# Attention scores on one core: stacked bfloat16 parts in place of float32, and the causal mask added by VectorE

**Trace summary.** One profiled execution on the slowest core, in us unless ns is written; L12 is line 12 of the kernel. 1 busy time (PEld: TensorE's weight loads), 2 busy tenths in 40 slices (PEclk: granted clock), 3 DMA queues, 4 the chain that ended last, 5 costly groups with the idle time before them and its releaser, 6 DMA issues.

```text
span 1311.9 us, 29447 instructions
## 1 busy us (share of the span) xinstructions
PE 1098.3 (84%) x11041; PEld 877.3 (67%) x11041; DVE 669.6 (51%) x2097; ACT 639.5 (49%) x1377; POOL 569.8 (43%) x708
## 2 busy tenths in 40 slices
PE   1787997999999999998899999999999988766560
PEld 0555664677677877777777877777777876665560
DVE  4445554646256754576356754576256734430303
ACT  0133332566556654665556655655556647433330
POOL 1022336323546454553545445554545454443405
PEclk8598888899999998999999988999999989887685
DMA  5085012464545545463444535453544644685561
GB/s 111 5 169 131 10 25 60 152 172 137 152 157 146 160 123 160 136 160 120 133 146 139 167 109 158 150 156 100 160 146 143 197 137 138 184 259 184 170 212 44
DMA packets 116468, 180.98 MB, mean 138 GB/s; under 512 B 12361, under 2 KB 79465, under 8 KB 116329
## 3 DMA queue, kind: packets, MB, share of 16 engines
q1 hardware_dynamic: 108136, 162.32, 42.9%
q0 software_dynamic: 8192, 16.79, 4.2%
HBM read 145.10 MB, written 38.68 MB: 140 GB/s over the span
## 4 chain that ended last, share of the span: by engine, by line
PE 57%; DVE 15%; ACT 7%; another core or an unknown queue 6%; DMA 6%; issue 5%; POOL 3%; SPq 1%; POOLq 0%; DVEq 0%; ACTq 0%
PE ps_ring L537 9%; PE ps_ring L546 9%; PE ps_quad L409 6%; PE ps_quad L443 4%; PE ps_quad L417 4%; PE ps_quad L439 4%; PE ps_ring L456 4%; DVE part_max L748 4%; ACT act L654 3%; PE ps_quad L413 2%; PE ps_ring L471 2%; DMA query_key_parts<-qk 2%; POOL picked L1030 2%; DMA picked<-sorted_outputs,place 2%
## 5 line engine op out<-in xcount | busy, mean ns | idle before, releaser
L748 DVE TENSOR_REDUCE part_max<-ps_quad 128x6 f32<-128x768 f32 x256 | 233.3, 953 | 219.8 <-PE ps_quad L417 159.7
L618 ACT ACTIVATE probs<-ps_quad 128x768 f32<-128x768 f32 x256 | 196.0, 809 | 212.8 <-PE ps_quad L443 207.8
L654 ACT ACTIVATE act<-ps_ring,weights 128x128 f32<-128x128 f32 x736 | 204.5, 380 | 174.9 <-PE ps_ring L537 84.2
L972 POOL TENSOR_SCALAR_AFFINE_SELECT probs<-probs 128x512 f32<-128x512 f32 x256 | 162.4, 646 | 268.6 <-ACT probs L618 264.9
L546 PE MATMUL ps_ring<-weights,act 128*128 128x128 f32 x1472 | 214.3, 293 | 34.7 <-issue 15.8
L546 PEld LDWEIGHTS ps_ring<-weights,act 128*128 128x128 f32 x1472 | 193.0, 204 | 54.6 <-issue 34.7
L537 PE MATMUL ps_ring<-tile_t,weights 128*128 128x128 f32 x1472 | 205.2, 287 | 15.4 <-DVE tile_y L877 8.6
L537 PEld LDWEIGHTS ps_ring<-tile_t,weights 128*128 128x128 f32 x1472 | 185.9, 199 | 31.2 <-issue 24.9
L977 POOL TENSOR_TENSOR rstd<-var_eps,power 128x4 f32<-128x4 f32 x56 | 57.9, 1035 | 273.7 <-DVE var_eps L704 273.7
L1030 POOL DMA_INDIRECT picked<-sorted_outputs,place x128 | 123.8, 967 | 86.6 <-issue 86.4
L409 PE MATMUL ps_quad<-k,q 32*128 32x256 f32 x1024 | 129.5, 472 | 37.6 <-DMA q<-query_key_parts 21.6
(11 more groups left out here) (130 smaller groups left out, 1376.1 us busy)
## 6 DMA issues: line engine op xcount, KB each, us to landing
weights<-expert_weights SPq DMA_DIRECT2D x184, 578.0 KB
tile_rows<-sorted_rows SPq DMA_DIRECT2D x56, 192.0 KB
sorted_outputs<-tile_y SPq DMA_DIRECT2D x56, 192.0 KB
query_key_parts<-qk SPq DMA_DIRECT2D x32, 256.0 KB
k<-query_key_parts SPq DMA_DIRECT2D x64, 64.0 KB
q<-query_key_parts SPq DMA_DIRECT2D x64, 64.0 KB
sorted_rows<-zeros SPq DMA_DIRECT2D x2, 1472.0 KB, 10.7
xs<-in_L_attn_x SPq DMA_DIRECT2D x8, 256.0 KB, 6.4
```

Of the source, the lines that this page charges most:

```text
L618: sc.activation(probs[:, r % PROBS, 2 * a:2 * a + 2, :], ps_quad[:, 2 * a:2 * a + 2, 0:3 * P], ACT.Exp, scale=HD ** -0.5).then_inc(pair_fr ...
L654: ins = sc.activation(act[:, k % ACTS, f, :], bank(use)[:, f * P:(f + 1) * P], ACT.Gelu_apprx_tanh, bias=weights[:, k % WEIGHTS, 2 * F + f ...
L748: dve.tensor_reduce(part_max[:, :, heads, j].rearrange("p c i -> p i c"), ps_quad[:, heads, 0:3 * P].rearrange("p i (c k) -> p i c k", c=3 ...
L972: pool.affine_select(out=both, in_=both, compare_op=ALU.is_ge, fill=0.0, base=0, pattern=[[0, 2], [0, 2], [1, P]], channel_multiplier=-1). ...
```

**Starting point.**

| | before |
|---|---|
| time, median of 3 runs | 1311.48 us (1309.23 to 1312.16) |
| profiled execution, its own time | 1313.65 us |
| span of its profile | 1311.9 us |
| TensorE (PE) busy, matmuls | 1098.3 us, 84% |
| VectorE (DVE) busy | 669.6 us, 51% |
| ScalarE (ACT) busy | 639.5 us, 49% |
| GpSimd (POOL) busy | 569.8 us, 43% |
| chain that ended last | PE 57%, DVE 15%, ACT 7% |

**Reference program.**

```
x = x + 0.5 * block(layernorm(x), weights)
x = x + dilated_attention(layernorm(x))        # rate 4
x = x + 0.5 * block(layernorm(x), weights)

block(x):                                       # 16 heads of 8 features
    q, k, v = split(x @ w_qkv)
    scores  = q k^T / sqrt(8), causal mask
    o       = softmax(scores) v, then @ w_o
    h       = layernorm(x + o) * g1 + b1
    gates   = the top 2 of 8 experts by softmax(h @ wg), renormalised
    moe     = sum over experts: gate * (gelu(h @ w1 + bb1) @ w2 + bb2)
    return layernorm(h + moe) * g2 + b2
```

**Change tried.** Queries and keys are each split into three bfloat16 parts (high, middle, low), and six products of parts are stacked along the contraction, 48 rows of a strip of 64 partitions, so one bfloat16 matmul stands where a float32 matmul stood. The remaining 16 rows of a strip carry the row maxima, each as a high and a low bfloat16 part, which arrive by a DMA. ScalarE and VectorE make the parts; DRAM holds them, and the stacks come back with some parts several times. The mask matmuls are gone: VectorE adds the mask while it copies the two diagonal blocks out of PSUM, and takes their maxima from the copy. The first scores come three halves ahead of their exponents instead of two. Some set-up work moves to other engines or later places, and five buffers of rows are held (KEPT) in place of six.

```diff
+STRIPS = 2
+STRIP = 64
+PAIRS = HEADS // STRIPS
+PRODUCTS = 6
+RUNS = (((0, 2), (2, 3), (5, 1)), ((0, 3), (3, 1), (4, 2)))
+STACK = HD * PRODUCTS
+KEPT = 5
...
-            put(half - 2, "scores_0", ("scores", n, j))
-            put(half - 2, "scores_1", ("scores", n, j + 1))
+            put(half - 3, "scores_0", ("scores", n, j))
+            put(half - 3, "scores_1", ("scores", n, j + 1))
             put(half, "exps_0", ("exps", n, j))
             put(half, "exps_1", ("exps", n, j + 1))
             put(half, "weigh_0", ("weigh", n, j))
             put(half + 1, "weigh_last", ("weigh", n, j + 1))
-        put(2 * n - 1, "misc_3", ("shift", n))
+        put(2 * n - 2, "weigh_0", ("shift", n))
+        put(2 * n - 2, "first_b", ("shift_in", n))
         put(2 * n + 2, "misc_2", ("rows", n, 0), ("rows", n, 1))
 
     for m in range(JOBS):
         first = 4 * m
-        put(first - 5, "misc_2", ("norm", m))
-        put(first - 5, "misc_3", ("norm_apply", m))
-        put(first - 4, "misc_1", ("turn", m))
-        put(first - 4, "misc_2", ("project", m, 1))
-        put(first - 4, "second_c", ("spread", m, 1))
-        put(first - 4, "misc_3", ("project", m, 0))
-        put(first - 4, "end", ("spread", m, 0))
+        put(first - 5, "scores_0", ("norm", m))
+        put(first - 5, "misc_1", ("norm_apply", m))
+        put(first - 5, "misc_2", ("turn", m))
+        put(first - 5, "second_c", ("project", m, 1))
+        put(first - 5, "weigh_0", ("rest", m, 1), ("project", m, 0))
+        put(first - 5, "misc_3", ("middle", m, 1))
+        put(first - 5, "first_b", ("rest", m, 0))
+        put(first - 5, "end", ("middle", m, 0))
+        put(first - 4, "scores_0", ("low", m, 1), ("low", m, 0))
+        put(first - 4, "first_c", ("spread_out", m, 1), ("spread_out", m, 0))
+        put(first - 4, "misc_1", ("spread_in", m, 1))
+        put(first - 4, "weigh_last", ("spread_in", m, 0))
...
-            def spread(m, which):
-                rows = parts[m % 2, which]
-                into = (q4, k4)[which]
-                freed(sp, ("project", m, which))
-                sp.dma_start(rows, qk[:, which, :]).then_inc(parts_out[which], 16)
+                                 zeros.unsqueeze(1).broadcast_to([P, TILES, D])).then_inc(zeroed, 16)
+
+            def spread_out(m, which):
+                sp.wait_ge(split_ready[which], m + 1)
+                for i in range(STRIPS):
+                    sp.dma_start(parts[m % 2, which, i].rearrange("n d j t -> (d j) n t"),
+                                 qk[STRIP * i:STRIP * (i + 1), which, :, :]).then_inc(parts_out[which], 16)
+
+            def spread_in(m, which):
+                into = (q_stack, k_stack)[which]
                 if m >= 2:
-                    if which:
-                        pair_used(sp, ("exps", 2 * m - 3, GROUPS - 1), 1)
-                    else:
-                        freed(sp, ("shift", 2 * m - 3))
-                elif m == 0 and which:
-                    sp.wait_ge(const_dve, CONSTANTS_DVE)
-                    sp.wait_ge(const_pool, CONSTANTS_POOL)
-                sp.wait_ge(parts_out[which], 16 * (m + 1))
-                of_head = rows.rearrange("(j i d) t -> i d j t", j=GROUPS, i=4)
-                for i in range(4):
-                    sp.dma_start(into[32 * i + 4:32 * i + 4 + HD, m % 2, :, :], of_head[i]
-                                 ).then_inc(parts_in[which][m % 2], 16)
+                    pair_used(sp, ("exps", 2 * m - 3, GROUPS - 1), 1)
+                elif which:
+                    sp.wait_ge(keys_set, m + 1)
+                sp.wait_ge(parts_out[which], 16 * STRIPS * (m + 1))
+                for i in range(STRIPS):
+                    for place_of_run, count in RUNS[which]:
+                        at = STRIP * i + HD * place_of_run
+                        sp.dma_start(into[at:at + HD * count, m % 2, :, :].rearrange("p j t -> p (j t)"),
+                                     parts[m % 2, which, i, 0:count].rearrange("n d j t -> (n d) (j t)")
+                                     ).then_inc(parts_in[which][m % 2], 16)
+
+            def shift_in(n):
+                freed(sp, ("shift", n))
+                if n >= 4:
+                    pair_used(sp, ("exps", n - 4, GROUPS - 1), 1)
+                for i in range(STRIPS):
+                    rows = slice(STRIP * i + STACK, STRIP * (i + 1))
+                    sp.dma_start(q_stack[rows, n // 2 % 2, :, n % 2 * S:n % 2 * S + S],
+                                 shift_rows[rows, n % 2, :].unsqueeze(1).broadcast_to([STRIP - STACK, PAIRS, S])
+                                 ).then_inc(shifted[n % 2], 16)
...
                 no = QUAD_NO["scores", n, j]
                 for a in range(2):
                     if no:
                         pe.wait_ge(pair_free[a], no)
-                    for i in (2 * a, 2 * a + 1):
-                        rows = slice(32 * i, 32 * i + SLOT)
-                        pe.matmul(ps_quad[:, i, 0:S], q4[rows, par, j, at + P:at + S], k4[rows, par, j, at:at + S],
-                                  start=True, stop=True, tile_position=(32 * i, 0))
-                    for i in (2 * a, 2 * a + 1):
-                        rows = slice(32 * i, 32 * i + SLOT)
-                        pe.matmul(ps_quad[:, i, S:3 * P], q4[rows, par, j, at:at + P], k4[rows, par, j, at:at + P],
-                                  start=False, stop=True, tile_position=(32 * i, 0), skip_group_check=True)
-                for a in range(2):
-                    for i in (2 * a, 2 * a + 1):
-                        mm = pe.matmul(ps_quad[:, i, P:3 * P], ident_bf[:, :],
-                                       causal[:, :].unsqueeze(1).broadcast_to([P, 2, P]), start=False, stop=True,
-                                       skip_group_check=True)
+                    q, k = q_stack[:, par, 2 * j + a, at:at + S], k_stack[:, par, 2 * j + a, at:at + S]
+                    for i in range(STRIPS):
+                        rows = slice(STRIP * i, STRIP * i + STACK)
+                        pe.matmul(ps_quad[:, 2 * a + i, 0:S], q[rows, P:S], k[rows, :], start=True, stop=True,
+                                  tile_position=(STRIP * i, 0))
+                    for i in range(STRIPS):
+                        rows = slice(STRIP * i, STRIP * i + STACK)
+                        mm = pe.matmul(ps_quad[:, 2 * a + i, S:3 * P], q[rows, 0:P], k[rows, 0:P], start=False,
+                                       stop=True, tile_position=(STRIP * i, 0), skip_group_check=True)
                     mm.then_inc(pair_full[a], 1)
...
                 if j == 0:
-                    freed(pe, ("shift", n))
+                    pe.wait_ge(shifted[n % 2], 16 * STRIPS * (n // 2 + 1))
                 for a in range(2):
                     pe.wait_ge(pair_free[a], QUAD_NO["exps", n, j])
-                    for i in (2 * a, 2 * a + 1):
-                        rows = slice(32 * i, 32 * i + SLOT)
-                        pe.matmul(ps_quad[:, i, 0:P], k4[rows, par, j, at + P:at + S], q4s[rows, n % 2, j, P:S],
-                                  start=True, stop=True, tile_position=(32 * i, 0))
-                    for i in (2 * a, 2 * a + 1):
-                        rows = slice(32 * i, 32 * i + SLOT)
-                        mm = pe.matmul(ps_quad[:, i, P:3 * P], k4[rows, par, j, at:at + P], q4s[rows, n % 2, j, :],
-                                       start=True, stop=True, tile_position=(32 * i, 0))
+                    q, k = q_stack[:, par, 2 * j + a, at:at + S], k_stack[:, par, 2 * j + a, at:at + S]
+                    for i in range(STRIPS):
+                        rows = slice(STRIP * i, STRIP * (i + 1))
+                        pe.matmul(ps_quad[:, 2 * a + i, 0:P], k[rows, P:S], q[rows, P:S], start=True, stop=True,
+                                  tile_position=(STRIP * i, 0))
+                    for i in range(STRIPS):
+                        rows = slice(STRIP * i, STRIP * (i + 1))
+                        mm = pe.matmul(ps_quad[:, 2 * a + i, P:3 * P], k[rows, 0:P], q[rows, :], start=True, stop=True,
+                                       tile_position=(STRIP * i, 0))
                     mm.then_inc(pair_full[a], 1)
...
             def project(m, which):
-                if which:
-                    if m:
-                        sc.wait_ge(parts_out[which], 16 * m)
-                    full(sc, ("project", m, which))
-                    sc.activation(qk[:, which, :], bank(("project", m, which)), ACT.Copy
-                                  ).then_inc(free_sem(("project", m, which)), 1)
+                if m:
+                    sc.wait_ge(parts_out[which], 16 * STRIPS * m)
+                full(sc, ("project", m, which))
+                sc.activation(qk[:, which, 0, :], bank(("project", m, which)), ACT.Copy).then_inc(split_hi[which], 1)
+
+            def middle(m, which):
+                freed(sc, ("project", m, which))
```

(130 more changed lines are left out.)

91 lines of the change are left out of this document (55 added, 36 removed).

**After the run.** New time over old: 1.0967, so slower.

The kernel became slower: 1441.19 us median (1428.63 to 1444.61, 10 runs) against 1311.82 us (1305.84 to 1319.24, 10 runs), a ratio of 1.0967, 95% interval 1.0930 to 1.1005. The profiled execution took 1439.29 us, its span 1437.5 us.

A forecast was written before the change was run, and what follows sets the result against it. VectorE, at 155 of 200 us, was to replace TensorE as the limit, 90% busy: 920 us become 791, the first 200 about 180, the last 192 stay, sum 1163, predicted 1160 us, range 1085 to 1225 us.

The forecast's parts named there:

- the strongest way to slower: Stacked reads and writes in the 16 jobs: 16 us each, 13 exposed, adding 208 us, kernel 1368 us; slower had chance 0.09.
- the gain that it kept on the other side: From 200 to 1120 us: 920 us become 791, kept while adding 208 us of exposed reads.
- The step: From 200 to 1120 us: TensorE relieved, VectorE more loaded and the new limit; each 200 us stretch becomes 172 us.
- VectorE's extra work of 30 us per 200: Masked copy and separate reductions on VectorE: about 1,650 ns against 953; with other work VectorE reaches 155 of 200 us.
- The gain on TensorE: Scores and masks on TensorE: 30 us per 200 in place of 70, so its busy time falls to about 146.
- The first 200 us: Start of the kernel, attention alone: claimed to shrink to about 180 us.
- The last stretch: Last 192 us of the kernel: little attention work, claimed to stay unchanged.
- A lower clock: TensorE with less work: at the tail's clock of 0.75 its 146 us become 189 per 200; called a smaller risk.

**Why the prediction was wrong.**

Forecast was 1160 us, faster with a chance of 0.89; measured was 1441.19 us against 1311.82.

**The main cause is the read of the stacked queries and keys, which each job waits for.** The change turns 0.52 MB of float32 reads per job into 1.57 MB of stacked parts, starts them only after a split into three parts, and asks for them earlier, three halves ahead of the exponents. TensorE idles 138.3 us in 16 waits for them, where the kernel before waited 21.6 us in 5. Without these reads in jobs 2 to 15 the kernel took 1.0291 of the time before in place of 1.0967, some 88 us less of the 126 that the change lost on that chip; with the scores two halves ahead in place of three, and all bytes still read, it took 1.0436. The prediction had this case, written as the strongest way to slower: reads that take 16 us at 150 GB/s, 13 us of them exposed, 1368 us. The mechanism was right; what failed was to give it a chance of 0.09 and no term in the sum. Its 1368 us also came from the wrong parts: 208 us of exposed reads were too many, and the gain that it kept on the other side did not come. The rows bore a term: 2.36 MB at 150 GB/s is 16 us, a half was 74.0 / 4 = 18.5 us at the pace of the kernel before, shorter still at the pace forecast, and the order puts write, issue and read inside less than one. Measured in one job: 21.9 us from the first write to the last read's landing, 9.8 of them exposed, and 8.6 on average over the jobs.

**The second cause is the mask on VectorE.** The step said that VectorE's extra work of 30 us per 200 matters only as far as it becomes the limit. Its size was nearly right: 1,777 ns for a pair of heads, where 1,650 was taken and 953 was before. But VectorE never was the limit, busy 127 to 138 of 200 us, and the work still cost time: with the mask matmuls back on TensorE and nothing else changed the kernel took 1.0508, some 60 us less. With the mask gone from VectorE, TensorE's waits for VectorE fell from 146.2 to 83.9 us, and VectorE's share of the chain that ended last from 28% to 19%. The release of the PSUM banks is the smaller part of this: a pair's banks are free after 684 + 416 = 1,100 of the 1,777 ns, where it was 953, and the waits for that release fell by 12 of these 62 us. The work stands in the one queue in which the norms and the experts' outputs wait too: TensorE's wait for the normalised rows that it turns fell from 43.8 to 22.0 us (7.9 in the kernel before, whose order has more places between the two). That the mask costs is shown by the run; that it costs through the queue is read from these waits.

**The gain on TensorE was sized by busy time, and came out far smaller.** The step took TensorE from 186 to 146 of 200 us and let the stretch shrink to where another engine is 90% busy, 172 us. The busy time of these lines did fall, from 3.8 to 1.9 us per group of four heads as sums of overlapping lines (the forecast took 1.4 of TensorE's own time). That TensorE is busy 146 of 200 us in the changed kernel too is luck: each job takes 79.8 us there in place of 74.0, so for the work that the forecast meant it is some 157 (an estimate, 146 x 79.8 / 74.0). With reads and mask both taken back the kernel took 0.9893 of the time before, with TensorE busy 947.5 us in place of 1098.3. These 1.1% are the rest of the change with its slower start in it: that kernel issues the first write of job 2's queries and keys 37 us later than the kernel before, and then takes 843 us to that of job 15 in place of 895. In the steady part, jobs 7 to 15, a job took 71.9 us against 74.0, 3% less where 14% was forecast; in jobs 2 to 7 it took 53.5 against 60.6. TensorE was at 491 of 600 us, VectorE at 367, ScalarE at 372, and the chain ran through TensorE, ScalarE, VectorE and GpSimd in turn (33, 19, 19 and 8%). At 92% busy TensorE set the pace; at 82% the chain shows no single engine, and hand-overs in a fixed order are the reading that is left. TensorE's waits bear it out as far as they go: 92.6 us for ScalarE and 90.7 for VectorE over that kernel's span, where the kernel before had 47.3 and 67.8. What would shorten them was not tried, so this stays argued.

**A third cost was not in the sum at all.** The first 200 us were forecast to shrink to about 180; instead the changed kernel is 42 us late with the first write of job 2. Most of that is one wait. The maxima now travel by a DMA in SyncE's queue. Once, at the start, it stands behind 34 us of issues that pack the expert weights, and TensorE waits 23.86 us. With these issues spread out the kernel took 1.0744, 2.2 points better, and was 18 us late there; what makes up these 18 was not taken apart. In the kernel before VectorE added the maxima itself, and no such wait could arise.

**The rest.** The last stretch was forecast unchanged at 192 us; from the last job's first write of queries and keys to the end the changed kernel took 7 us longer than before (314.9 against 308.1), and that write stands earlier in its order, so no loss of this stretch is shown. A lower clock was named as a smaller risk. The granted clock over the span did fall, from 0.91 to 0.82; what that cost by itself was not measured. It was 0.81 to 0.86 in the runs of the changed kernel and 0.83 to 0.90 in those that took back the reads, the mask, both or the third half of lead, so a part of what each gave back may have come through the clock.

**What to carry to other kernels.**

A lead in a fixed order has two ends: taking scores earlier gives the maxima time and takes the same time from the transfer that feeds the scores. Count, for each transfer, the slots between its issue and its first reader, and compare that with write, landing, issue and read together; where they come out within a few us of each other, the wait belongs in the sum and not in the range. When the engine that sets the pace is relieved, do not let the time shrink until the next engine is 90% busy: work added to an engine through whose queue other engines' hand-overs pass costs time long before that engine is full.

**What the runs showed of the hardware.**

The reads of 1.57 MB fill the DMA engines at a low rate: a DMA share of 0.98 to 1.05 from 656 to 670 us with 138 to 161 GB/s, where the same kernel moves 242 GB/s at a share of 0.80 from 640 to 648 us. Their packets of 8,192 bytes took 0.72 us in the median over the span, 11.4 bytes per ns, against 25.8 for the 4,624-byte packets of the weights (from the trace's records of packets); cutting the rows to 2,048 bytes brought 13.2. Another queue of the same trace has 66 packets of 8,192 bytes with a median of 0.38 us, so the length alone does not make them slow. Why they are slow stays open.

The Trainium skill, in "DMA: Bandwidth & Descriptors", section "Why a DMA increments its semaphore by 16 and not by 1", says that a DMA issued from SyncE runs on the largest number of engines up to 16 that divides the slowest dimension of both its sides, and on the lowest-numbered ones. By that rule, and as an estimate from it, reads of 8, 16 and 24 partitions run on 8, 16 and 12 engines, and the first eight engines carry 16 rows of a job's 192 where an even share is 12. No run here shows the engines one by one, and the reads were not regrouped to try it.

TensorE's clock fell while it waited: 1.00 granted from 656 to 664 us, 0.54 from 664 to 670 us, when it did nothing (near the lower of its two levels, 1.2 GHz), 0.88 over the next 20 us. The Trainium skill, in "TensorE: Matmul & The Clock Gate", section "What's actually happening", states that an idle TensorE drops to 1.2 GHz; the trace agrees with its 0.54. Over the span it was 0.82 against 0.91 before, and the experts' first matmul took 311 ns in the mean between 400 and 1000 us where it took 284 before.
